# One joint square root per step in the first pass of a four-layer graph network, and passes that start while the one before them drains

**Trace summary.** One profiled execution on the slowest core, in us unless ns is written; L12 is line 12 of the kernel. 1 busy time (PEld: TensorE's weight loads), 2 busy tenths in 40 slices (PEclk: granted clock), 3 DMA queues, 4 the chain that ended last, 5 costly groups with the idle time before them and its releaser, 6 DMA issues. The chain is left out here.

```text
span 3503.8 us, 50706 instructions
## 1 busy us (share of the span) xinstructions
PE 2586.6 (74%) x10375; PEld 1496.5 (43%) x10375; DVE 2971.6 (85%) x13052; ACT 2572.7 (73%) x6495; POOL 1859.3 (53%) x1714
## 2 busy tenths in 40 slices
PE   0778888888887677768860466885777788599995
PEld 0345444444444444434430454443666444344442
DVE  4799999999999789959989796998999599677775
ACT  0799999999999857768880244887999588645453
POOL 0877777777777477747740003775000577324444
PEclk7898898988889888889985677998788899799998
DMA  1455554444434334435540894565444355423331
GB/s 44 138 175 170 179 149 140 137 143 140 143 137 146 140 112 145 133 99 169 173 137 16 253 289 155 170 174 145 137 147 143 118 168 175 129 76 103 103 102 54
DMA packets 230395, 490.89 MB, mean 140 GB/s; under 512 B 54642, under 2 KB 113138, under 8 KB 230086
## 3 DMA queue, kind: packets, MB, share of 16 engines
q1 hardware_dynamic: 178886, 410.12, 34.9%
q0 software_dynamic: 51200, 77.54, 9.9%
HBM read 277.95 MB, written 211.32 MB: 140 GB/s over the span
## 5 line engine op out<-in xcount | busy, mean ns | idle before, releaser
L538 POOL DMA_INDIRECT S<-t,homei x600 | 637.9, 1063 | 888.2 <-issue 880.9
L1173 PE MATMUL PS<-BUF,whT 128*128 128x512 f32 x1476 | 694.0, 602 | 3.6 <-ACT BUF L1461 3.6
L735 DVE BATCH_NORM_STATS2 st<-BUF 128x6 f32<-128x128 f32 x2952 | 603.5, 277 | 8.0 <-DMA BUF<-in_x_dram 4.1
L1188 PE MATMUL PS<-ident,BUF 128*128 128x128 f32 x2952 | 425.9, 290 | 235.3 <-DMA BUF<-t 75.4
L1188 PEld LDWEIGHTS PS<-ident,BUF 128*128 128x128 f32 x2952 | 356.7, 150 | 396.6 <-issue 268.3
L1173 PE MATMUL PS<-BUF,ident 128*128 128x512 f32 x984 | 522.4, 656 | 0.0
L1469 ACT ACTIVATE BUF<-BUF,nm,rs 128x128 f32<-128x128 f32 x1184 | 476.5, 527 | 21.4 <-DVE nm L757 21.4
L1173 PE MATMUL PS<-bias,ones 3*128 3x512 bf16 x492 | 210.2, 427 | 369.6 <-DVE BUF L865 189.3
L1575 ACT ACTIVATE BUF<-BUF,nm,rs 128x128 f32<-128x128 f32 x984 | 392.1, 479 | 40.6 <-DVE nm L911 40.1
L1173 PE MATMUL PS<-wsc,BUF 128*128 128x128 f32 x1968 | 398.2, 346 | 0.0
L744 DVE BATCH_NORM_AGGREGATE mv<-st 128x2 f32<-128x6 f32 x4536 | 357.6, 151 | 22.2 <-issue 0.2
(11 more groups left out here) (217 smaller groups left out, 4618.6 us busy)
## 6 DMA issues: line engine op xcount, KB each, us to landing
t<-BUF SPq DMA_DIRECT2D x147, 520.0 KB
BUF<-t SPq DMA_DIRECT2D x147, 512.0 KB
t<-BUF SPq DMA_DIRECT2D x122, 512.0 KB, 2.9
BUF<-in_x_dram SPq DMA_DIRECT2D x97, 512.0 KB
out_dram<-BUF SPq DMA_DIRECT2D x97, 512.0 KB
BUF<-keep_d SPq DMA_DIRECT2D x50, 512.0 KB, 5.7
BUF<-same_d SPq DMA_DIRECT2D x25, 512.0 KB, 5.8
BUF<-take_d SPq DMA_DIRECT2D x25, 512.0 KB, 5.7
```

Of the source, the lines that this page charges most:

```text
L538: g_.indirect_dma_start(out=S[:, t, 0:width], out_offset=None, in_=table[:, :], in_offset=bass.IndirectOffsetOnAxis(ap=index[:, t:t + 1], ...
L735: ins = v.bn_stats(stats[:, j, :], src_[:, j, :])
L1173: return te.matmul(o, a, b, start=start, stop=stop)
L1188: ins = te.transpose(o[:, j, :], source[:, j, :], ident[:, :])
```

**Timings so far.**

- median of three runs: 3504.04 us (3500.35 to 3505.31)
- profiled execution: 3505.65 us, span 3503.8 us
- busy, of the span: TensorE 74%, VectorE 85%, ScalarE 73%, GpSimd 53%
- 300 to 600 us (AB): VectorE busy 285.85 us, ScalarE 287.81 us, TensorE 247.46 us, GpSimd 220.30 us
- 1170 to 1230 us in steps of 10 (AB to L0), VectorE busy: 6.58, 8.84, 8.52, 6.93, 0.11, 5.25 us
- 1490 to 1530 us (L0 to C1), VectorE busy: 4.82, 6.41, 5.19, 3.87 us
- 2160 to 2180 us (L1 to C2), VectorE busy: 2.23, 8.96 us
- 2420 to 2460 us (C2 to L2), VectorE busy: 9.54, 7.56, 0.00, 9.13 us
- 2710 to 2760 us (L2 to C3), VectorE busy: 3.44, 6.24, 3.25, 0.00, 2.17 us
- 3030 to 3080 us (C3 to L3), VectorE busy: 7.32, 0.00, 2.50, 2.71, 6.44 us

**Computes.**

```python
def _layernorm(x, axis=-1, eps=1e-05):
    m = jnp.mean(x, axis=axis, keepdims=True)
    v = jnp.var(x, axis=axis, keepdims=True)
    return (x - m) / jnp.sqrt(v + eps)

# layer 0: u = segment_sum(h[src], dst); layernorm(relu(u @ W.T) + h) * gamma + beta
# layer 1: z = h @ W; attention softmax over the edges of a receiver; sum of alpha * z[src]
# layer 2: hn = layernorm(h) * gamma + beta; hn @ W_self + mean of hn[src] @ W_neigh + b
# layer 3: messages h[src] @ W_msg.T + b_msg + embed[type], summed; GRU cell for all nodes
x = _layernorm(x + layer0(x));  x = _layernorm(x + layer1(x))
x = _layernorm(x + layer2(x));  x = _layernorm(x + layer3(x))
```

**Modification.** In AB, three norms of a step (norm 1 of group i, norm 2 of group i - 3, norm 3 of group i - 6) get their roots by one operation: the variances are kept in one tile, VectorE makes the five arguments in three operations that follow one another, ScalarE takes one Sqrt of 40 values, VectorE one reciprocal and two products. The order of the stages on the engines is new, as are some offsets. At the borders of the passes, most calls of `finish` go: the first four loads of the next pass are issued in the last iterations of the pass before, and each first writer waits for the last reader or the store of its buffer.

```diff
 def unrolled(steps, stages):
-    lag = max(o for o, _ in stages)
+    stages = [(o, body, (more + [0])[0]) for o, body, *more in stages]
+    lag = max(o + more for o, _, more in stages)
     for i in range(steps + lag):
-        for o, body in stages:
-            if 0 <= i - o < steps:
+        for o, body, more in stages:
+            if 0 <= i - o < steps + more:
                 body(i - o, (i - o) % R)
...
+    MID, LATE = 3, 6
...
+        mvj, nmj = sb("mvj", [P, R, 3, W, 2]), sb("nmj", [P, R, 3, W])
+        arg, sdj, rsj = sb("arg", [P, R, 5, W]), sb("sdj", [P, R, 5, W]), sb("rsj", [P, R, 5, W])
...
+        AHEAD = {"L0": "AB", "C1": "L0", "C2": "L1", "L2": "C2", "C3": "L2", "L3": "C3"}
... SyncE: loads of the next pass, ahead
+            def first_four(q, body, late):
+                return (q.steps + late, body, R - q.steps)
...
+            load_c3, c3 = last_layer(3, ("ya", "u"), [first_four(ph["C3"], load3, 3)])
+            l2 = l2 + [first_four(ph["L2"], load_c3, 3)]
...
-            finish(pool, "AB")
... VectorE, L0
                 def relu(g, r):
+                    if g == 0:
+                        finish(dve, "AB")
+                        step(v.memset(ones, 1.0), "one0")
...
-                finish(dve, "L0")
... VectorE, AB
-            def inverse(g, r):
-                dve.wait_ge(*q.done("sq2", g))
-                v.reciprocal(rsq[:, r], sdq[:, r]).then_inc(st["rc2"], 1)
+            def arguments(i, k):
+                for g, name in ((i, "ag1"), (i - MID, "ag2"), (i - LATE, "ag3")):
+                    if 0 <= g < ND:
+                        dve.wait_ge(*q.done(name, g))
+                v.tensor_scalar(arg[:, k, 0:3, :], mvj[:, k, :, :, 1], EPS, None, ALU.add).then_inc(st["arg"], 1)
+                dve.wait_ge(*qj.done("arg", i, 1))
+                hold()
+                v.scalar_tensor_tensor(arg[:, k, 3, :], arg[:, k, 1, :], EPS, mvj[:, k, 1, :, 1], ALU.mult, ALU.add)\
+                    .then_inc(st["arg"], 1)
+                dve.wait_ge(*qj.done("arg", i, 2))
+                hold()
+                v.scalar_tensor_tensor(arg[:, k, 4, :], arg[:, k, 3, :], EPS, mvj[:, k, 1, :, 1], ALU.mult, ALU.add)\
+                    .then_inc(st["arg"], 1)
+
+            def inverse(i, k):
+                dve.wait_ge(*qj.done("sqj", i))
+                v.reciprocal(rsj[:, k], sdj[:, k]).then_inc(st["rcj"], 1)
+
+            def shift(i, k):
+                dve.wait_ge(*qj.done("rcj", i))
+                v.scalar_tensor_tensor(nmj[:, k, 1, :], mvj[:, k, 1, :, 0], -1.0, rsj[:, k, 4, :], ALU.mult, ALU.mult)\
+                    .then_inc(st["shj"], 1)
+
+            def shifts(i, k):
+                dve.wait_ge(*qj.done("rcj", i))
+                v.scalar_tensor_tensor(nmj[:, k, 0:3:2, :], mvj[:, k, 0:3:2, :, 0], -1.0, rsj[:, k, 0:3:2, :], ALU.mult, ALU.mult)\
+                    .then_inc(st["nmj"], 1)
...
             unrolled(q.steps, [
-                (4, inverse),
-                (4, shift),
-                (6, third),
-                (1, rc_stage(q, "rc1", "sq1", sd1, rs1)),
-                (4, factors),
-                (1, nm_stage(q, "nm1", "rc1", mv1, rs1, nm1)),
+                (1, inverse, LATE),
                 (6, bn_stage(q, "bn3", st3, O3, lambda g, r: q.done("x3", g))),
+                (1, shift, LATE),
+                (1, shifts, LATE),
+                (0, bn_stage(q, "bn1", st1, lambda r: ring(X_, r), lambda g, r: q.moved("ldx", g, r))),
                 (3, bn_stage(q, "bn2", st2, lambda r: wide(2 * (r % 2)), lambda g, r: q.done("y", g))),
-                (3, ag_stage(q, "ag2", "bn2", st2, mv2)),
-                (7, rc_stage(q, "r3", "sq3", sd2, rs2)),
-                (6, ag_stage(q, "ag3", "bn3", st3, mv3)),
-                (0, bn_stage(q, "bn1", st1, lambda r: ring(X_, r), lambda g, r: q.moved("ldx", g, r))),
-                (7, nm_stage(q, "nm2", "r3", mv3, rs2, nm2)),
-                (0, ag_stage(q, "ag1", "bn1", st1, mv1))])
-            finish(dve, "AB")
-
-            finish(dve, "G0")
+                (6, joint_ag("ag3", "bn3", st3, 2, LATE)),
+                (0, joint_ag("ag1", "bn1", st1, 0, 0)),
+                (3, joint_ag("ag2", "bn2", st2, 1, MID)),
+                (5, factors),
+                (0, arguments, LATE),
+                (5, third)])
             ones = OW[:, :, :, D:DF]
-            step(v.memset(ones, 1.0), "one0")
... ScalarE, AB
+            def roots(i, k):
+                act.wait_ge(*qj.done("arg", i))
+                s.activation(sdj[:, k], arg[:, k], ACT.Sqrt, bias=zeroc[:, 0:1]).then_inc(st["sqj"], 1)
...
             unrolled(q.steps, [
-                (5, copy(q, "ev", "tr", lambda r: ring(A2_, r % 2), wide(4), "yw", 2)),
                 (4, hn),
                 (1, xn),
-                (8, x3),
-                (3, roots),
-                (6, root(q, "sq3", "ag3", sd2, var(mv3))),
-                (0, root(q, "sq1", "ag1", sd1, var(mv1)))])
-            finish(act, "AB")
-            act.wait_ge(*V.at("one0"))
+                (0, roots, LATE),
+                (7, x3),
+                (4, copy(q, "ev", "tr", lambda r: ring(A2_, r % 2), wide(4), "yw", 2))])
... TensorE, gated passes
                 def gates(h):
                     def f(g, r):
                         pe.wait_ge(*q.done("ev", g))
+                        if g == 0:
+                            finish(pe, AHEAD[name], ("sto", "sdp", "sdr"))
...
-                finish(pe, name)
```

More of the change, by code:

```diff
@@ L214, in gnn_program @@
         ph["HG"] = phase(GS, "", "get:4")
-        ph["AB"] = phase(ND, LN1 + " xn gm y bn2 ag2 sq2:3 rc2 fd nm3 hn tr ev yw x3 bn3 ag3 sq3 r3 nm2 apa", "ldx sto st2")
+        ph["AB"] = phase(ND, "bn1 ag1 xn gm y bn2 ag2 fd hn tr ev yw x3 bn3 ag3 apa", "ldx sto st2")
+        ph["ABJ"] = phase(ND + LATE, "arg:3 sqj rcj nmj shj", "")
         ph["L0"] = phase(T // W, "ts sc h rel " + LN1 + " xn gm y bn2 ag2 sq2 rc2 nm2 apa sdp sdr", "own:8 ldm sto")
@@ L233, in finish, with last_in @@
                 eng.wait_ge(rg[k[0]][k[1]] if isinstance(k, tuple) else st[k], n)
-        def begins_after(eng, *names):
-            for n in names:
-                finish(eng, n)
+        AHEAD = {"L0": "AB", "C1": "L0", "C2": "L1", "L2": "C2", "C3": "L2", "L3": "C3"}
+        def last_in(q, r):
+            return max(g for g in range(q.steps) if g % R == r)
         X_, O_, A_ = 0, 32, 65
@@ L356, in dense, with load_x @@
                 unrolled(ph[name].steps, [(0, load), (lag, store)])
-            def load_x(q, g, r, source, freed, first=X_):
+            def load_x(q, g, r, source, freed, first=X_, prior=None, was=()):
                 if q.old(g):
@@ L362, in load_x @@
                         sp.wait_ge(*q.done(k, g - R))
+                        hold()
+                elif prior is not None:
+                    for k in was:
+                        sp.wait_ge(*prior.done(k, last_in(prior, r)))
                         hold()
@@ L373, in store_nodes, with seq_part, spread @@
                 sp.dma_start(dest, ap).then_inc(rg[key][r], 16)
+            def seq_part(t, g, n):
+                if isinstance(g, int):
+                    return t[g * n * D:(g + 1) * n * D]
+                return t[DS(g * (n * D), n * D)]
+            def spread(t, g, n):
+                return seq_part(t, g, n).rearrange("(o f) -> o f", o=1).to_broadcast([P, n * D])
             sp.wait_ge(*V.at("wcx"))
@@ L392, in store3, with slot_phase @@
                 store_nodes(q, g, r, nodes(tab3, g), A3_, "st2")
[L393 to L406, removed]
+            unrolled(q.steps, [(0, load), (5, store12), (7, store3)])
+            qa = ph["AB"]
+            for r in range(R):
+                if r < 2:
+                    sp.wait_ge(*qa.moved("st2", last_in(qa, r + 2), r + 2))
+                    hold()
+                else:
+                    sp.wait_ge(*qa.done("y", last_in(qa, r)))
+                    hold()
+                sp.dma_start(flat(ring(M_, r)), spread(same_d, r, W)).then_inc(rg["ldm"][r], 16)
+            def slot_phase(name, table, freed_x, keep, lag, dest, take=None, rows=lambda r: OW[:, r], early=False, ahead=()):
                 q = ph[name]
                 def load(g, r):
-                    if table is not None:
-                        load_x(q, g, r, tiles(slots(table), g, W)[:, :, 0:D], freed_x)
                     if take is not None:
@@ L416, in load @@
                         sp.dma_start(flat(ring(A_, r % 2)), spread(take, g, W)).then_inc(rg["lda"][r], 16)
+                    if table is not None and take is None:
+                        load_x(q, g, r, tiles(slots(table), g, W)[:, :, 0:D], freed_x, prior=ph["C2"], was=("y",))
                     if q.old(g):
@@ L419, in load @@
                         hold()
+                    elif early:
+                        sp.wait_ge(*ph["C2"].done("w", ph["C2"].steps - 1))
+                        hold()
```

(182 more changed lines are left out.)

9 lines of the change are left out of this document (2 added, 7 removed).

**Outcome.** New time over old: 1.073, so slower.

The changed kernel took 3760.26 us (median; 3758.49 to 3762.3) against 3504.68 us before in the same comparison: 1.073 times as long, 95% interval 1.0711 to 1.0748. That is slower by 256 us, where a time 104 us shorter was forecast.

A forecast was written before the change was run, and what follows sets the result against it. The prediction took VectorE and ScalarE, both about 95% busy in the opening pass, as the bound there. From 3504 us it took 50 for the steps and 60 for the borders: 3394, stated as 3400 us, range 3335 to 3462.

The forecast's parts named there:

- The step that failed: Opening pass: a step of 1,024 nodes falls from 11.3 to 10.8 us, VectorE and ScalarE both being about 95% busy.
- the gain of the joint root and its order: Opening pass: one joint root and earlier products take 0.5 us off each of 98 steps, about 50 us.
- The reason given: Opening pass: VectorE's two products L757 lose 1.3 us of a step waiting for GpSimd's multiplication; the new order makes them earlier.
- the borders: Six borders between passes: loads ahead and waits for single readers give back 8 to 12 us each, about 60 us together.
- The rival named: Opening pass: GpSimd's multiplication catches the chained additions every step, 103 us more, 60 back at borders: 3547 us; chance of slower 0.07.

**Why the prediction was wrong.**

**The main cause of the slowdown.** In the opening pass, SyncE issues the next load of x only after a store that waits for the rows of x3 (the result of the third norm, made on ScalarE) in the same iteration. The change put those rows behind the joint root on ScalarE, and the joint root needs the statistics of the load before. So each load waited for nearly the whole step of its predecessor, and its own way into the buffer, 5.3 us in the step shown, lay bare: VectorE stood still 4.9 us per step, and a step took 15.0 us in place of 11.32. With both stores of that pass issued one iteration later, and nothing else altered, the kernel took 3392 us in place of 3760: 368 us hung on the place of two stores in SyncE's order. That wait was gone from the trace (0.0 in place of 197.8 us in 600).

**The step that failed.** The prediction said that a step of the opening pass would fall from 11.3 to 10.8 us, because it counted work on VectorE and ScalarE, where both were about 95% busy. It took for granted that loads come in time, as they did before, and gave SyncE's order no term. The whole diff has the store and x3 moved from offset 8 to 7, and x3 placed behind the root; the timeline before the change has the load right behind that store, about 7.5 us ahead of its use. In the changed kernel a load took 5.1 us (median) from its issue to its first reader. By that figure the load had had about 2 us to spare, and no sentence of the prediction asked what would use it up. The opening pass got 316.6 us longer instead of 50 us shorter.

**What was right: the gain of the joint root and its order.** The gain forecast for them, 0.5 us off each of 98 steps and 50 us in all, is there once the loads are free: with the border changes alone the kernel took 3455 us, with the whole change and both stores later 3392 us, 63 us less. Averaged over the pass, a step then takes 10.6 us in place of 11.2. The reason given, that two products of VectorE would no longer wait for GpSimd's multiplication, came true in part: these two, 835 ns each before, are now one of 164 ns, but the product of the second norm, 203 ns before, is caught in their place and takes 910 ns. The three together took 1.87 us a step before and 1.07 us then. ScalarE was busy 10.0 us a step in place of 10.8. No run had the joint root without the new order, so what each gave stays open.

**What was right: the borders.** About 60 us was forecast for six borders, 8 to 12 us at each. Behind the opening pass the changed kernel took 61.7 us less by the traces; with the border changes alone the kernel took 3455 us against 3504, 49 us less; by its trace that was 58 us less behind the opening pass, 4 us more within it and a start 1.3 us later. The sum is shown, its share per border is not. The prediction read a loss of 15 to 30 us per border from its table; the stretches there add up to about 9 to 35 us without VectorE. At the first border the first scan of VectorE still came 13.3 us after the last product of the pass (13.0 us before), because its load waited for the last stores; the gain there came in the next steps, where rows gathered ahead were ready: the relu of the third group came 33.9 us after that last product in place of 42.0.

**The sum.** The two terms of the forecast make 50 + 60 = 110 us less, and the change with the two stores later measured 112 us less than before (3392 against 3504); by its trace, 59 us of that lie in the opening pass and 56 us behind it, against a start 2.6 us later. So close a sum is partly luck, since the 0.5 us and the 8 to 12 us were taken from larger figures without being worked out. The change as it was made had much the same two gains and a third term of 368 us the other way.

**The rival named.** The prediction's way to a slower time, 3547 us, was GpSimd's multiplication holding the three chained additions. In the changed kernel those additions took 198, 168 and 167 ns, hardly disturbed, and GpSimd itself waited 196 us in 600 for its rows: a right direction with the wrong mechanism. The multiplication does hold VectorE where the load comes sooner. With the store of x3 alone issued one iteration later, the product that makes the factors took 1040 ns on average in place of 161, and the first addition 521 ns in place of 198. That is part of why that repair reached only 3567 us; the other part is that the load still stood behind the store of these factors, for which VectorE was idle 66 us in 600.

**Rivals put to the test.** With x3 placed ahead of the root on ScalarE and the stores left alone, the kernel took 3635 us, 126 us less than the change. A theory in which the joint root costs the time would have had no gain from making the root later. The theory of the queue has one; that it was only about 40% of the 323 us expected was explained after the run: the load is still behind the store that waits for the factors.

**What to carry to other kernels.**

A queue that issues loads and stores in program order joins every load to the producer of the store ahead of it. When a stage is moved within its iteration, follow the ring from the statistics of a load to the stage, its store, the next load and its landing, and ask whether it closes within one iteration. Where the producer now depends on this iteration's load, put the store one iteration later. Engines that are 95% busy tell what is gained if the data come in time; the slack of the load, from its issue to its use, tells whether they will.

**What the runs showed of the hardware.**

GpSimd's multiplication of 1,024 values per partition held some operations of VectorE and let others pass. With both stores of the opening pass issued one iteration later, this is one step in VectorE's timeline:

```profile
605.58 2.15 DVE L944 SCALAR_TENSOR_TENSOR BUF<-BUF,PS 128x128 f32<-128x128 f32 x8
...
605.97 2.36 POOL L612 TENSOR_TENSOR BUF<-BUF,gam_b 128x1024 f32<-128x1024 f32 x1 [1.16 <-ACT BUF L1579]
...
607.65 0.39 DVE L907 RECIPROCAL rsj<-sdj 128x40 f32<-128x40 f32 x1
```

Eight sums with one tensor in PSUM, and a reciprocal with one input, ran beside it at 2.15 and 0.39 us, as they do without it (2.15 and 0.40 us in the changed kernel at 609.78 and 611.85). The product of the factors, with two inputs in SBUF, took 0.16 us by itself and 2.30 us when it began 0.09 us after the multiplication (with the store of x3 alone issued later); it ended 0.05 us after it. The Trainium skill, SBUF — State Buffer, section "SBUF: two separate sides", says that VectorE and GpSimd share a pair of ports which whichever starts first locks for its whole instruction, and that a VectorE operation with two SBUF inputs is among those that need the pair when the GpSimd operation reads SBUF; the rows of this product agree.

One input in SBUF was no safeguard in these runs. With x3 placed ahead of the root on ScalarE, the first of the chained additions, which reads one tensor, and the second, which reads two, were each caught in some steps:

```profile
655.46 2.41 POOL L612 TENSOR_TENSOR BUF<-BUF,gam_b 128x1024 f32<-128x1024 f32 x1 [0.82 <-ACT BUF L1579]
655.69 2.21 DVE L895 TENSOR_SCALAR arg<-mvj 128x24 f32<-128x24 f32 x1
...
668.80 2.35 POOL L612 TENSOR_TENSOR BUF<-BUF,gam_b 128x1024 f32<-128x1024 f32 x1 [5.89 <-ACT BUF L1579]
668.86 2.30 DVE L898 SCALAR_TENSOR_TENSOR arg<-arg,mvj 128x8 f32<-128x8 f32 x1
```

Both ended 0.01 to 0.03 us after the multiplication, and take 0.18 and 0.17 us when it does not run. Why the reciprocal passed and the first addition did not, these runs do not show.
